# Routed experts in half tiles: two experts per visit on two column tiles, the second one's weights gathered from memory, the two choices added at the end

## The chip, the cores and the metric

One core of a Trainium2 chip runs the whole program. The metric is device microseconds of one execution. Three runs of the kernel before took 361.09, 361.18 and 364.83 us, median 361.18 us. One more execution was recorded by the profiler.

## The reference, cut to what matters

The input is `x` of shape (4, 256, 256): 4 sequences of 256 tokens with 256 channels, 1,024 tokens in all. A first block (a bidirectional decaying scan, two 256x256 gates and a linear recurrence) gives `x1`. A second scan gives the rows `xt` that a feed-forward layer with experts reads; its output is added to `x1`:

```
logits = xt @ w_router.T                        # 1024 x 8
scores = sigmoid(logits); topk_w, topk_i = top_k(scores, 2); topk_w /= sum(topk_w)
gate = silu(xt @ wg[e].T); up = xt @ wu[e].T    # per expert e of 8: 256 -> 640
y[e] = (gate * up) @ wd[e].T                    # 640 -> 256
out  = sum over the two chosen experts of topk_w * y[e]
out += the same form with 2 shared experts, weight 1, for every token
```

Everything is float32. Each token has two chosen experts, so there are 2,048 (token, expert) pairs, and which expert gets how many is known only while the program runs.

## The kernel before

**Scans and shared experts.** The four sequences go through the scans on VectorE and ScalarE one after the other (0 to about 150 us). TensorE meanwhile does the gates and the two shared experts. `BASE` (x1 plus the shared experts) is stored to `out` by SyncE. Expert weights live in the SBUF tensor `WE`, 10 slots of 3,840 columns (2,560 for gate and up, 1,280 for down). Four routed experts are loaded early; the other four slots serve as scratch space for the scans and are loaded at 140 to 163 us.

**Routing.** VectorE turns the scores into a slot number for each of the 2,048 pairs. Slots are sorted by expert, and each expert's slots are padded to whole tiles of 128, so that there are at most 16 + 7 = 23 tiles (`NTILES`). GpSimd scatters the rows of `XR` (256 channels, first choice, two weights, token number) into the DRAM buffer `slots` by 16 indirect DMAs of 128 rows (line 423). `slots` was filled with zero rows ahead, so an unused slot is a zero row that is added to a dummy row of `out`.

**Visits.** A visit handles one tile of 128 slots, all of one expert; all 23 are always made. SyncE loads the slot rows (line 355). TensorE transposes them (`slot_x`, line 1103), multiplies by gate and up with the 128 slots as the stationary operand and the weights as the moving one (`gate_up`, line 1114: blocks of 512, 512 and 256 columns, two contraction halves each), transposes the 128x640 activation (`act_t`, line 1123), and multiplies by down (`down`, line 1130: 5 instructions of 256 columns). ScalarE does silu (line 613) and two copies, VectorE the product (line 940) and the weighting (line 947). GpSimd adds the 128 rows to `out` by an indirect DMA that accumulates in memory (line 432); each waits for the one before it. TensorE's order for visit t is: transpose the slots of t+1, transpose the activation of t-1, gate and up of t, down of t-1.

The trace has two hardware matmuls, each with a weight load of its own (PEld), for each float32 matmul of the program: 12 for gate and up of a visit, 10 for down. A transpose is one.

Of the kernel before, what the change touches and what calls it, by code (L numbers as in the profile page):

```python
# [19 lines left out]
ALU = mybir.AluOpType  # L20
# [18 lines left out]
NTILES = 2 * TT + E - 1  # L39
NPAD = NTILES + 1  # L40
# [11 lines left out]
def build(nc, ctx, xT, fT_d, params, winT, wgateT, wrT, wall, slots, out):  # L52
# [129 lines left out]
    s_turn = sem("turn")  # L182
# [6 lines left out]
    Z1 = sb("z_first", [P, CC, T])  # L189
# [5 lines left out]
    ACTS = sb("shared_act", [P, NSH, IC, T])  # L195
    TG = sb("tanh_gate", [P, 2, T])
    TGG = sb("gate_times_tanh", [P, 2, T])
    WIN = sb("w_in", [P, 2, CC, C])
# [10 lines left out]
    WT = sb("slot_weight", [P, NPAD])  # L209
    WM = sb("slot_weight_tmp", [P, NPAD])  # L210
    TK = sb("slot_token", [P, NPAD])
# [12 lines left out]
    CMP = sb("compare", [P, NPAD, E])  # L224
# [5 lines left out]
    EJF = sb("tile_expert", [P, NPAD])  # L230
    EJI = sb("tile_expert_i", [P, NPAD], I32)
    WS = sb("weight_sum", [P, TT])
    IOE = sb("iota_e", [P, TT, E])
    IO128 = sb("iota_128", [P, E, E])
    IOJ = sb("iota_tiles", [P, NPAD, E])
# [48 lines left out]
    dead = WE[:, E, :]  # L284
# [26 lines left out]
    def _(sp):  # L311
# [14 lines left out]
        sp.dma_start(slot_v, ZROW[:, :].unsqueeze(1).to_broadcast([P, NPAD, ROW])).then_inc(s_slots_init, 16)  # L326
        sp.dma_start(out[NTOK:NTOK + P, :], ZROW[:, 0:C]).then_inc(s_out_stored, 16)
# [22 lines left out]
        with sp.Fori(1, NPAD // 2) as h:  # L350
            for p in range(2):
                t = sp.snap(2 * h + p)
                sp.wait_ge(s_xt_done, t - 1)
                sp.wait_ge(s_w_done, t - 1)
                sp.dma_start(XS[:, p:p + 1, :], tiles[:, bass.ds(t, 1), :]).then_inc(xs[p], 16)

    @block.gpsimd
    def _(pool):
# [14 lines left out]
        g.iota(ZROW[:, ROW - 1:ROW], [[0, 1]], base=NTOK, channel_multiplier=1, **exact).then_inc(s_zrow, 2)  # L373
        g.iota(XR[:, :, ROW - 1], [[P, TT]], base=0, channel_multiplier=1, **exact).then_inc(s_tokc, 1)
        g.iota(IOE[:, :, :], [[0, TT], [1, E]], base=0, channel_multiplier=0, **exact).then_inc(s_tri1, 1)
        g.iota(IO128[:, :, :], [[0, E], [P, E]], base=0, channel_multiplier=0, **exact).then_inc(s_tri1, 1)
        g.iota(IOJ[:, :, :], [[1, NPAD], [0, E]], base=0, channel_multiplier=0, **exact).then_inc(s_tri1, 1)
# [42 lines left out]
        for k in range(2):  # L420
            for tt in range(TT):
                j = k * TT + tt
                g.indirect_dma_start(slots, bass.IndirectOffsetOnAxis(SLI[:, j:j + 1], axis=0),  # L423
                                     XR[:, tt, :], None).then_inc(s_rows_done, 16)

        def accumulate(t, p, first=False):
            pool.wait_ge(s_y_done, t + 1)
            if not first:
                pool.wait_ge(s_acc, 16 * t)
            pool.sem_inc(s_turn, 1)  # L430
            pool.wait_ge(s_out_stored, 16 * (B + 1))
            g.indirect_dma_start(out, bass.IndirectOffsetOnAxis(TI[:, p:p + 1], axis=0), YB[:, p, :],  # L432
                                 None, compute_op=ALU.add).then_inc(s_acc, 16)

        accumulate(0, 0, first=True)
        with pool.Fori(0, NTILES // 2) as h:
            for k in range(2):
                accumulate(2 * h + (1 + k), (1 + k) % 2)
        pool.wait_ge(s_acc, 16 * NTILES)

# [12 lines left out]
    def _(act):  # L453
# [170 lines left out]
        with act.Fori(0, NTILES // 2) as h:  # L624
            for k in range(2):
                t = act.snap(2 * h + (1 + k))
                p = (1 + k) % 2
                act_t(t - 1)
                slot_x(t + 1, 1 - p)
                silu(t, p, False)  # L630
# [3 lines left out]
    def _(dve):  # L634
# [223 lines left out]
        dve.wait_ge(s_tri1, 4)  # L858
# [29 lines left out]
        v.tensor_tensor(CMP[:, 0:E, :], INC[:, :, TT - 1:TT].to_broadcast([P, E, E]), IO128[:, :, :],  # L888
                        ALU.is_gt).then_inc(s_r_cmp, 1)
        dve.wait_ge(s_r_cmp, 1)  # L890
        v.tensor_reduce(NT[:, :], CMP[:, 0:E, :], AX_X, ALU.add).then_inc(s_r_red, 1)
# [5 lines left out]
        v.tensor_scalar(ST[:, :], ST[:, :], float(P), -1.0, ALU.mult, ALU.add).then_inc(s_r_ct, 1)  # L897
# [13 lines left out]
        v.tensor_tensor(CMP[:, :, :], IOJ[:, :, :], CT[:, :].unsqueeze(1).to_broadcast([P, NPAD, E]),  # L911
# [5 lines left out]
        dve.wait_ge(s_r_ejm, 1)  # L917
        v.tensor_copy(EJI[:, :], EJF[:, :]).then_inc(s_ej_done, 1)
        for c in range(NSH * IC):
            shared_act(M, c)  # L920
# [4 lines left out]
        def weights(t, p, loads):  # L925

            dve.wait_ge(xs[p], loads)
            c1 = (slice(t, t + 1) if isinstance(t, int) else bass.ds(t, 1))
            v.tensor_scalar(WM[:, c1], XS[:, p, C:C + 1], EJF[:, c1], XS[:, p, C + 2:C + 3], ALU.is_equal,
                            ALU.mult).then_inc(s_w0_done, 1)  # L930
            v.tensor_copy(TK[:, c1], XS[:, p, C + 3:C + 4])
            dve.wait_ge(s_w0_done, t + 1)
            v.tensor_tensor(WT[:, c1], WM[:, c1], XS[:, p, C + 1:C + 2], ALU.add).then_inc(s_w_done, 1)

        def gate_up(t, p, first):
            dve.wait_ge(s_sg_done, t + 1)
            dve.wait_ge(s_up_done, t + 1)
            if not first:
# [3 lines left out]
        def weighted(t, p, wait_acc):  # L942
            dve.wait_ge(s_dn_done, t + 1)
            if wait_acc:
                dve.wait_ge(s_acc, 16 * (t - 1))
            c1 = (slice(t, t + 1) if isinstance(t, int) else bass.ds(t, 1))
            v.tensor_scalar(YB[:, p, :], psGU[p][:, GU:GU + C], WT[:, c1], None, ALU.mult)  # L947
            v.tensor_copy(TI[:, p:p + 1], TK[:, c1]).then_inc(s_y_done, 1)  # L948

        weights(0, 0, 16)  # L950
        gate_up(0, 0, True)

        for t in (1, 2):
            weights(t, t % 2, 16 * (t // 2 + 1))
            gate_up(t, t % 2, False)
            weighted(t - 1, (t - 1) % 2, False)
        with dve.Fori(1, NTILES // 2) as h:
            for k in range(2):
                t = dve.snap(2 * h + (1 + k))
                p = (1 + k) % 2  # L960

                weights(t, p, (h + (1 + k)) * 16)
                gate_up(t, p, False)
                weighted(t - 1, 1 - p, True)
        weighted(NTILES - 1, (NTILES - 1) % 2, True)

    @block.tensor
    def _(pe):
# [126 lines left out]
        def expert(t):  # L1095
            c1 = (slice(t, t + 1) if isinstance(t, int) else bass.ds(t, 1))
            return pe.value_load(EJI[0:1, c1], min_val=0, max_val=E - 1)

        def slot_x(t, p, loads):
            pe.wait_ge(xs[p], loads)  # L1100
# [5 lines left out]
        def gate_up(t, p, wait_y):  # L1106
            e = expert(t)
            pe.wait_ge(s_xst_done, t + 1)
            for b0 in range(0, GU, 512):
                if b0 == 1024 and wait_y:  # L1110
# [91 lines left out]
```

## Time and profile before

| | |
|---|---|
| median of three runs | 361.18 us |
| the profiled execution's own time | 361.75 us |
| its span | 360.0 us |
| TensorE busy in the span | 87%, matmuls x1337 |
| TensorE busy from 182 to 347 us | 164.21 of 165.00 us |
| VectorE / ScalarE / GpSimd busy | 52% / 35% / 19% |
| DMA traffic | 35.28 MB, mean 98 GB/s |

The span has three parts. Up to about 156 us the scans on VectorE and ScalarE set the pace. From 156 to 182 us the 16 scatters on GpSimd do, with TensorE busy on the last shared expert work and on filler matmuls. From 182 us to the end TensorE's visits do, in an unbroken stream at the full clock. Busy times of matmuls overlap with their neighbours, so that the spacing of the pieces in the chain of waits, not the mean duration, says what one costs.

### The profile page before, as it was taken

What the parts mean: (1) busy time and instruction counts of PE and PEld (TensorE: products, weight loads), DVE (VectorE), ACT (ScalarE), POOL (GpSimd) and SP (SyncE); (2) the same over time, 40 slices, a digit from 0 to 9 for tenths busy, and PEclk for the clock granted to TensorE, in tenths of its full rate; (3) what the DMA queues carried; (4) which work ended last, traced back from release to release, by engine and by line L of the source; (5) the groups of instructions that cost most, each with busy time, mean ns of one, the idle gap of its engine ahead of it and who ended that gap; (6) DMA issues with size and microseconds to landing.
All of it is one profiled execution on the core that took longest, in us unless ns stands there. A gap on an engine that the chain in (4) does not pass through costs nothing.

```text
span 360.0 us, 4708 instructions
## 1 busy us (share of the span) xinstructions
PE 311.9 (87%) x1337; PEld 235.5 (65%) x1338; DVE 187.7 (52%) x428; ACT 127.3 (35%) x234; POOL 69.7 (19%) x82
## 2 busy tenths in 40 slices
PE   0363959998998898899989999999999999999980
PEld 0242848876877687788846676667766776677660
DVE  5989889888999899684011123212222222122220
ACT  6043735865676567112041212221222222222210
POOL 5815000000000000057401111311131113111221
PEclk9996998999999999999999999999999999999996
DMA  8999930000000002995311311231123112321121
GB/s 257 441 338 366 426 163 0 0 31 0 0 0 29 0 1 92 391 375 212 103 46 30 46 29 29 42 46 30 29 42 45 30 29 34 50 33 29 29 24 20
DMA packets 15356, 35.28 MB, mean 98 GB/s; under 512 B 1649, under 2 KB 13041, under 8 KB 14065
## 3 DMA queue, kind: packets, MB, share of 16 engines
q1 hardware_dynamic: 11120, 29.86, 23.2%
q0 software_dynamic: 4080, 5.15, 9.4%
q10 hardware_dynamic: 144, 0.14, 0.3%
q8 instruction: 5, 0.08, 0.1%
q14 instruction: 7, 0.05, 0.0%
HBM read 25.62 MB, written 9.52 MB: 98 GB/s over the span
## 4 chain that ended last, share of the span: by engine, by line
PE 49%; DVE 24%; issue 8%; POOL 8%; ACT 6%; DMA 3%; DVEq 0%; ACTq 0%; SPq 0%; POOLq 0%
PE ps L1114 28%; PE ps L1130 13%; POOL slots L423 4%; DVE sb_weights L685 4%; DVE sb_weights L688 4%; PE ps L1123 3%; PE ps L1018 2%; DVE sb_weights L697 2%; DVE sb_gate_times_tanh L761 1%; PE ps L1103 1%; DVE sb_weights L718 1%; DVE sb_weights L702 1%; ACT L491 1%; ACT sb_z_first L493 1%; ACT sb_z_first L491 1%
## 5 line engine op out<-in xcount | busy, mean ns | idle before, releaser
L1114 PE MATMUL ps<-sb_weights,sb_slot_x_t 128*128 x276 | 102.8, 522 | 0.8 <-ACT sb_slot_x_t L621 0.7
L1114 PEld LDWEIGHTS ps<-sb_weights,sb_slot_x_t 128*128 128x128 f32 x276 | 50.7, 190 | 46.3 <-issue 45.2
L1018 PE MATMUL ps<-sb_x_t,sb_weights 128*128 128x256 f32 x320 | 73.0, 387 | 7.5 <-DVE sb_shared_act L767 7.5
L1018 PEld LDWEIGHTS ps<-sb_x_t,sb_weights 128*128 128x128 f32 x320 | 61.4, 194 | 17.3 <-DVE sb_shared_act L767 9.1
L940 DVE TENSOR_TENSOR sb_weights<-sb_weights,ps 128x640 f32<-128x640 f32 x23 | 18.9, 821 | 91.9 <-PE ps L1114 91.9
L432 POOL DMA_INDIRECT out<-sb_weights,sb_slot_token_idx x23 | 35.8, 1555 | 142.0 <-DVE sb_slot_token_idx L948 139.1
L1130 PE MATMUL ps<-sb_weights 128*128 x230 | 53.5, 380 | 0.9 <-ACT sb_weights L617 0.9
L1130 PEld LDWEIGHTS ps<-sb_weights 128*128 128x128 f32 x230 | 43.7, 190 | 6.9 <-issue 1.1
L1029 PE MATMUL ps<-sb_weights,sb_shared_act 128*128 128x256 f32 x160 | 37.0, 384 | 4.2 <-DVE sb_shared_act L767 4.2
L423 POOL DMA_INDIRECT slots<-sb_x_rows,sb_slot_idx x16 | 15.6, 977 | 128.6 <-DVE sb_slot_idx L909 124.0
L617 ACT COPY sb_weights<-ps 128x640 f32<-128x640 f32 x23 | 15.9, 692 | 69.5 <-PE ps L1123 69.5
L1029 PEld LDWEIGHTS ps<-sb_weights,sb_shared_act 128*128 128x128 f32 x160 | 29.9, 190 | 10.3 <-DVE sb_shared_act L767 6.6
L613 ACT ACTIVATE sb_weights<-ps 128x640 f32<-128x640 f32 x23 | 16.2, 703 | 56.9 <-PE ps L1114 56.9
L1037 PE MATMUL ps<-sb_weights,sb_ident 128*128 128x256 f32 x28 | 9.8, 523 | 23.2 <-DVE sb_weights L708 15.1
L947 DVE TENSOR_SCALAR sb_weights<-ps,sb_slot_weight 128x256 f32<-128x256 f32 x23 | 11.1, 484 | 34.5 <-PE ps L1130 34.5
L543 ACT ACTIVATE sb_tanh_gate<-ps 128x256 f32<-128x256 f32 x40 | 14.4, 377 | 34.3 <-PE ps L1018 17.7
L1037 PEld LDWEIGHTS ps<-sb_weights,sb_ident 128*128 128x128 f32 x28 | 7.5, 277 | 24.7 <-issue 14.8
L761 DVE SCALAR_TENSOR_TENSOR sb_gate_times_tanh<-sb_tanh_gate,ps 128x256 f32<-128x256 f32 x40 | 16.5, 413 | 4.9 <-ACT sb_tanh_gate L543 4.9
L688 DVE TENSOR_TENSOR_SCAN sb_weights<-sb_weights 128x515 f32<-128x515 f32 x16 | 18.8, 1216 | 0.4
L685 DVE TENSOR_TENSOR_SCAN sb_weights<-sb_weights 128x515 f32<-128x515 f32 x16 | 18.7, 1209 | 0.0
L767 DVE TENSOR_TENSOR sb_shared_act<-sb_gate_times_tanh,ps 128x256 f32<-128x256 f32 x40 | 16.8, 419 | 1.1
L1123 PE MATMUL ps<-sb_ident,sb_weights 128*128 128x128 f32 x115 | 16.4, 273 | 0.8 <-DVE sb_weights L940 0.8
(149 smaller groups left out, 292.7 us busy)
## 6 DMA issues: line engine op xcount, KB each, us to landing
sb_weights<-wall SPq DMA_DIRECT2D x10, 1920.0 KB, 14.0
slots<-sb_zero_row SPq DMA_DIRECT2D x1, 3120.0 KB, 26.1
sb_slot_rows<-slots SPq DMA_DIRECT2D x24, 130.0 KB, 2.1
out<-sb_base_rows SPq DMA_DIRECT2D x4, 256.0 KB, 2.1
sb_weights<-fT SPq DMA_DIRECT2D x1, 768.0 KB, 5.9
sb_weights<-xT SPq DMA_DIRECT2D x1, 768.0 KB, 7.3
out<-sb_weights,sb_slot_token_idx POOLq DMA_INDIRECT x23, 3.8
sb_weights<-fT SPq DMA_DIRECT2D x1, 256.0 KB, 3.5
```

Source lines behind the costliest of these rows:

```text
L423: g.indirect_dma_start(slots, bass.IndirectOffsetOnAxis(SLI[:, j:j + 1], axis=0), XR[:, tt, :], None).then_inc(s_rows_done, 16)
L432: g.indirect_dma_start(out, bass.IndirectOffsetOnAxis(TI[:, p:p + 1], axis=0), YB[:, p, :], None, compute_op=ALU.add).then_inc(s_acc, 16)
L685: last = v.tensor_tensor_scan(SBK[:, k, ::-1], D[L][:, ::-1], EK[:, k, ::-1], 0.0, ALU.mult, ALU.add)
L688: last = v.tensor_tensor_scan(SF[:, k, :], D[L], EK[:, k, :], 0.0, ALU.mult, ALU.add)
L761: v.scalar_tensor_tensor(TGG[:, c % 2, :], TG[:, c % 2, :], 1.0, PS[:, c % 4, 0:T], ALU.add, ALU.mult).then_inc(s_tgg_done, 1)
L940: v.tensor_tensor(GA, SG, psGU[p][:, I:2 * I], ALU.mult).then_inc(s_ga_done, 1)
L1018: last = mm(PS[:, c % 4, g * T:(g + 1) * T], WE[:, E + j, a0:a0 + P], X2T[:, hc, :], start=(hc == 0), stop=(hc == CC - 1))
L1029: last = mm(psB[:, tt * C:(tt + 1) * C], ACTS[:, j, ic, tt * P:(tt + 1) * P], WE[:, E + j, a0:a0 + C], start=False, stop=(j + tt + ic == N ...
L1037: mm(PS[:, 0, 0:T], IDENT[:, :], XA[:, 0, 0:T], start=True, stop=True)
L1114: last = mm(psGU[p][:, b0:b0 + n], XST[:, p, hc, :], wflat[:, bass.ds(e * WCOLS + (hc * GU + b0), n)], start=(hc == 0), stop=(hc == CC - 1))
L1123: last = nc.tensor.transpose(psA[:, ic * P:(ic + 1) * P], GA[:, ic * P:(ic + 1) * P], IDENT[:, :])
L1130: last = mm(psGU[p][:, GU:GU + C], GAT[:, ic * P:(ic + 1) * P], wflat[:, bass.ds(e * WCOLS + (DOWN + ic * C), C)], start=(ic == 0), stop=( ...
```

## The change

Each expert's slots are now padded to halves of 64. There are at most 32 + 7 = 39 halves, two of which make one visit: 20 visits instead of 23. The two halves of a visit may belong to two experts. So every matmul of gate, up and down becomes two: slots 0 to 63 go to the first 64 columns of the array and PSUM partitions 0 to 63, with the weights of the first half's expert out of `WE` as before; slots 64 to 127 go to the other 64 columns and partitions 64 to 127, with weights out of a gather buffer. These buffers are filled for every visit by two indirect DMAs that GpSimd issues: 128 rows of 10,240 bytes (`second_gate_up`) and 128 rows of 5,120 bytes (`second_down`). Of each there are two buffers, laid over memory that is dead by then (the gate matrices with `Z1`, shared expert 0, part of the shared activation). A first choice is accumulated into row `token` of `out`, a second choice into row `1024 + token` (zeroed ahead), and one last DMA adds the second thousand rows to the first. The loops over visits on all engines are unrolled. VectorE gets a few small instructions more in the routing and one more per visit.

```diff
-NTILES = 2 * TT + E - 1
-NPAD = NTILES + 1
+HALF = P // 2
+NHALF = 2 * NTOK // HALF + E - 1
+NTILES = (NHALF + 1) // 2
...
-        sp.dma_start(out[NTOK:NTOK + P, :], ZROW[:, 0:C]).then_inc(s_out_stored, 16)
+        sp.dma_start(out[NTOK:2 * NTOK + P, :].rearrange("(j p) c -> p j c", p=P),
+                     ZROW[:, 0:C].unsqueeze(1).to_broadcast([P, TT + 1, C])).then_inc(s_out_stored, 16)
...
+        def second_gate_up(t):
+            g.indirect_dma_start(WBG[t % 2], None, wall_gu,
+                                 bass.IndirectOffsetOnAxis(GI[:, t:t + 1], axis=0)).then_inc((s_bg_a, s_bg_b)[t % 2], 16)
+        def second_down(t):
+            g.indirect_dma_start(WBD[t % 2], None, wall_dn,
+                                 bass.IndirectOffsetOnAxis(GI[:, t:t + 1], axis=0)).then_inc((s_bd_a, s_bd_b)[t % 2], 16)
...
+        for tt in range(TT):
+            scatter_rows(0, tt)
+        pool.wait_ge(s_gi, 1)
+        pool.wait_ge(s_gate_i, B)
+        pool.wait_ge(s_rc1, B)
+        second_gate_up(0)
+        for tt in range(TT):
+            scatter_rows(1, tt)
+        pool.wait_ge(s_gu_done, (B - 1) * NSH * IC + IC)
+        second_gate_up(1)
+        pool.wait_ge(s_down_done, B)
+        second_down(0)
+        second_down(1)
+        for t in range(NTILES):
+            if t + 2 < NTILES:
+                pool.wait_ge(s_up_done, t + 1)
+                second_gate_up(t + 2)
+            if t:
+                if t + 1 < NTILES:
+                    pool.wait_ge(s_dn_done, t)
+                    second_down(t + 1)
+                accumulate(t - 1)
+        accumulate(NTILES - 1)
         pool.wait_ge(s_acc, 16 * NTILES)
+        pool.dma_start(out[0:NTOK, :], out[NTOK:2 * NTOK, :], accum_op=ALU.add,
+                       max_dma_last_dim=4096).then_inc(s_comb, 16)
...
             pe.wait_ge(s_xst_done, t + 1)
+            pe.wait_ge(bg[p], 16 * (t // 2 + 1))
             for b0 in range(0, GU, 512):
...
-                    last = mm(psGU[p][:, b0:b0 + n], XST[:, p, hc, :], wflat[:, bass.ds(e * WCOLS + (hc * GU + b0), n)],
+                    a0 = hc * GU + b0
+                    mm(psGU[p][0:HALF, b0:b0 + n], XST[:, p, hc, 0:HALF], wflat[:, bass.ds(e * WCOLS + a0, n)],
+                       start=(hc == 0), stop=(hc == CC - 1))
+                    last = mm(psGU[p][HALF:P, b0:b0 + n], XST[:, p, hc, HALF:P], WBG[p][:, a0:a0 + n],
                               start=(hc == 0), stop=(hc == CC - 1))
...
             for ic in range(IC):
-                last = mm(psGU[p][:, GU:GU + C], GAT[:, ic * P:(ic + 1) * P],
-                          wflat[:, bass.ds(e * WCOLS + (DOWN + ic * C), C)], start=(ic == 0), stop=(ic == IC - 1))
+                a0 = ic * C
+                mm(psGU[p][0:HALF, GU:GU + C], GAT[:, ic * P:ic * P + HALF],
+                   wflat[:, bass.ds(e * WCOLS + (DOWN + a0), C)], start=(ic == 0), stop=(ic == IC - 1))
+                last = mm(psGU[p][HALF:P, GU:GU + C], GAT[:, ic * P + HALF:(ic + 1) * P],
+                          WBD[p][:, a0:a0 + C], start=(ic == 0), stop=(ic == IC - 1))
```

How the order of instructions moves on TensorE, around the end of gate and up and the start of down of a visit. Before:

```order
L1114 MATMUL ps<-sb_weights,sb_slot_x_t 128x256
L1097 TENSOR_LOAD sb_tile_expert_i
L1097 ISA x2
L1130 ISA [waits att_done]
L1130 MATMUL ps<-sb_weights 128x256
L1130 ISA
L1130 MATMUL ps<-sb_weights 128x256
```

After:

```order
L1165 MATMUL ps<-sb_weights,sb_slot_x_t 64x256
L1167 MATMUL ps<-sb_weights,sb_slot_x_t 64x256
L1146 TENSOR_LOAD sb_half_expert_i
L1146 ISA x2
L1185 ISA [waits second_down_a,att_done]
L1185 MATMUL ps<-sb_weights 64x256
L1187 MATMUL ps<-sb_shared_act,sb_weights 64x256
L1185 ISA
L1185 MATMUL ps<-sb_weights 64x256
L1187 MATMUL ps<-sb_shared_act,sb_weights 64x256
```

Each matmul has become a pair, first tile then second tile, with half as many output rows and as many columns streamed; down also waits for its gather.

GpSimd, from the first scatter on. Before:

```order
L423 DMA slots<-sb_x_rows,sb_slot_idx 3072x260 [waits xr,slots_init,xrc,sl_done]
L423 DMA slots<-sb_x_rows,sb_slot_idx 3072x260 x15
L432 DMA out<-sb_weights,sb_slot_token_idx 1152x256 [waits y_done,out_stored]
L436 UNCONDITIONAL_BRANCH
L436 ISA
L429 ISA [waits y_done]
L432 DMA out<-sb_weights,sb_slot_token_idx 1152x256 [waits acc,out_stored]
```

After:

```order
L445 DMA slots<-sb_x_rows,sb_slot_idx 2560x260 [waits xr,slots_init,xrc,sl_done]
L445 DMA slots<-sb_x_rows,sb_slot_idx 2560x260 x7
L449 DMA sb_w_in_and_z_first<-wall_gu,sb_second_rows 128x2560 [waits rc1,gate_i,second_rows]
L445 DMA slots<-sb_x_rows,sb_slot_idx 2560x260 x8
L449 DMA sb_weights<-wall_gu,sb_second_rows 128x2560 [waits gu_done]
L453 DMA sb_shared_act<-wall_dn,sb_second_rows 128x1280 [waits down_done]
L453 DMA sb_weights<-wall_dn,sb_second_rows 128x1280
L449 DMA sb_w_in_and_z_first<-wall_gu,sb_second_rows 128x2560 [waits up_done]
L449 DMA sb_weights<-wall_gu,sb_second_rows 128x2560 [waits up_done]
L453 DMA sb_shared_act<-wall_dn,sb_second_rows 128x1280 [waits dn_done]
L461 DMA out<-sb_weights,sb_slot_token_idx 2176x256 [waits out_stored,y_done]
```

One gather stands in the middle of the scatters, three behind them, and in each visit a gather for gate and up and one for down stand ahead of the accumulating DMA.

## Rows read from the trace of the kernel before

**Rows 1.** Chain of waits, from the routing to the second visit: start us, us, what.

```profile
156.08 1.22 POOL slots L423
157.31 0.30 issue
157.61 0.97 POOL slots L423
...
175.32 2.53 DMA slots<-sb_x_rows,sb_slot_idx
...
178.24 2.29 DMA sb_slot_rows<-slots
...
181.75 4.57 PE ps L1114 x12
...
187.29 0.77 PE ps L1123 x5
188.07 4.56 PE ps L1114 x12
```

**Rows 2.** Chain of waits, one visit in the middle, and the last full one.

```profile
264.84 2.16 PE ps L1130 x10
267.00 0.22 PE ps L1103 x2
267.22 0.55 PE ps L1123 x5
267.76 4.30 PE ps L1114 x12
...
344.28 2.17 PE ps L1130 x10
```

**Rows 3.** Busy time by window: window, length, each engine's busy us; PEclk, DMA share, GB/s.

```profile
0.00:36.00 36.00, 11.96 (x38) 9.47 (x40) 30.43 (x49) 13.51 (x26) 18.34 (x43) 0.91 0.99 351
...
145.00:163.00 18.00, 17.29 (x91) 15.19 (x91) 13.17 (x69) 3.63 (x9) 5.40 (x6) 1.00 0.98 377
...
182.00:347.00 165.00, 164.21 (x655) 110.49 (x654) 40.37 (x133) 38.65 (x68) 32.67 (x21) 1.00 0.23 36
```

**Rows 4.** Timeline, start of gate and up in one visit: start us, us, engine, line, operation.

```profile
267.49 0.30 PEld L1114 LDWEIGHTS ps<-sb_weights,sb_slot_x_t 128*128 128x128 f32 x2
267.60 4.46 PE L1114 MATMUL ps<-sb_weights,sb_slot_x_t 128*128 x12
268.03 0.19 PEld L1114 LDWEIGHTS ps<-sb_weights,sb_slot_x_t 128*128 128x128 f32 x1 [0.24 <-issue]
268.46 0.19 PEld L1114 LDWEIGHTS ps<-sb_weights,sb_slot_x_t 128*128 128x128 f32 x1 [0.24 <-issue]
```

**Rows 5.** Page, costliest groups, the weight loads of the visits: busy us, mean ns.

```profile
L1114 PEld LDWEIGHTS ps<-sb_weights,sb_slot_x_t 128*128 128x128 f32 x276 | 50.7, 190 | 46.3 <-issue 45.2
L1130 PEld LDWEIGHTS ps<-sb_weights 128*128 128x128 f32 x230 | 43.7, 190 | 6.9 <-issue 1.1
```

**Rows 6.** Timeline, the shortest matmuls of the program (8 columns).

```profile
146.57 0.96 PE L997 MATMUL ps<-sb_w_router,sb_x_t 128*128 128x8 f32 x8
```

**Rows 7.** Timeline and chain of waits, the end of the program.

```profile
348.01 3.74 DMA out<-sb_weights,sb_slot_token_idx
...
350.72 0.14 DVE L948 CAST sb_slot_token_idx<-sb_slot_token 128x1 uint32<-128x1 f32 x1
352.54 1.55 POOL L432 DMA_INDIRECT out<-sb_weights,sb_slot_token_idx  x1 [2.98 <-DMA out<-sb_weights,sb_slot_token_idx]
```

**Rows 8.** Page, DMA queues: packets, MB, share of 16 engines' span.

```profile
q1 hardware_dynamic: 11120, 29.86, 23.2%
q0 software_dynamic: 4080, 5.15, 9.4%
```

**Rows 9.** Page, DMA issues: count, KB each, median us from issue to landing.

```profile
sb_weights<-wall SPq DMA_DIRECT2D x10, 1920.0 KB, 14.0
...
sb_slot_rows<-slots SPq DMA_DIRECT2D x24, 130.0 KB, 2.1
...
out<-sb_weights,sb_slot_token_idx POOLq DMA_INDIRECT x23, 3.8
```

More of the change, by code:

```diff
@@ L38 @@
 DOWN = CC * GU
-NTILES = 2 * TT + E - 1
-NPAD = NTILES + 1
+HALF = P // 2
+NHALF = 2 * NTOK // HALF + E - 1
+NTILES = (NHALF + 1) // 2
+NHP = 2 * NTILES
+HPE = NTOK // HALF
 SEG = T + 1
@@ L49, with build @@
 EXP_LIM = float(np.exp(np.float32(LIM)))
-def build(nc, ctx, xT, fT_d, params, winT, wgateT, wrT, wall, slots, out):
+def build(nc, ctx, xT, fT_d, params, winT, wgateT, wrT, wall, wall_gu, wall_dn, slots, out):
     def sem(name):
@@ L349, in _ @@
         sp.dma_start(out_v[:, B - 1, :, :], BASE[:, :, :]).then_inc(s_out_stored, 16)
[L350 to L355, printed above, removed]
+        for t in range(2, NTILES):
+            sp.wait_ge(s_xt_done, t - 1)
+            sp.wait_ge(s_w_done, t - 1)
+            sp.dma_start(XS[:, t % 2, :], tiles[:, t, :]).then_inc(xs[t % 2], 16)
     @block.gpsimd
@@ L419, in _, with scatter_rows @@
         pool.wait_ge(s_slots_init, 16)
[L420 to L426, printed above, removed]
+        def scatter_rows(k, tt):
+            j = k * TT + tt
+            g.indirect_dma_start(slots, bass.IndirectOffsetOnAxis(SLI[:, j:j + 1], axis=0),
+                                 XR[:, tt, :], None).then_inc(s_rows_done, 16)
@@ L427, in accumulate @@
+        def second_gate_up(t):
[4 more added lines that the diff above has]
+                                 bass.IndirectOffsetOnAxis(GI[:, t:t + 1], axis=0)).then_inc((s_bd_a, s_bd_b)[t % 2], 16)
+        def accumulate(t):
             pool.wait_ge(s_y_done, t + 1)
-            if not first:
+            if t:
@@ L429, in accumulate @@
                 pool.wait_ge(s_acc, 16 * t)
-            pool.sem_inc(s_turn, 1)
             pool.wait_ge(s_out_stored, 16 * (B + 1))
-            g.indirect_dma_start(out, bass.IndirectOffsetOnAxis(TI[:, p:p + 1], axis=0), YB[:, p, :],
+            g.indirect_dma_start(out, bass.IndirectOffsetOnAxis(TI[:, t % 2:t % 2 + 1], axis=0), YB[:, t % 2, :],
                                  None, compute_op=ALU.add).then_inc(s_acc, 16)
[L435 to L438, printed above, removed]
+        for tt in range(TT):
+            scatter_rows(0, tt)
@@ L623, in _ @@
         silu(0, 0, True)
[L624 to L630, printed above, removed]
+        for t in range(1, NTILES):
+            act_t(t - 1)
+            if t + 1 < NTILES:
+                slot_x(t + 1, (t + 1) % 2)
+            silu(t, t % 2, False)
         act_t(NTILES - 1)
@@ L917, in _ @@
         dve.wait_ge(s_r_ejm, 1)
+        halves = EJF[:, :].rearrange("p (t h) -> p h t", h=2)
+        v.tensor_scalar(GIF[:, :], halves[:, 1, :], float(P), PIO[:, 0:1], ALU.mult, ALU.add).then_inc(s_r_gi, 1)
+        dve.wait_ge(s_r_gi, 1)
+        v.tensor_copy(GI[:, :], GIF[:, :]).then_inc(s_gi, 1)
         v.tensor_copy(EJI[:, :], EJF[:, :]).then_inc(s_ej_done, 1)
+        for h in range(2):
+            last = v.tensor_copy(EJV[h * HALF:(h + 1) * HALF, :], halves[h * HALF:(h + 1) * HALF, h, :])
+        last.then_inc(s_ejv, 1)
         for c in range(NSH * IC):
@@ L950, in _ @@
[L950 to L964, printed above, removed]
@@ L965, in _ @@
-        weighted(NTILES - 1, (NTILES - 1) % 2, True)
+            v.tensor_scalar(YB[:, p, :], psGU[p][:, GU:GU + C], WT[:, t:t + 1], None, ALU.mult)
+            dve.wait_ge(s_tk_done, t + 1)
+            v.tensor_copy(TI[:, p:p + 1], TK[:, t:t + 1]).then_inc(s_y_done, 1)
+        dve.wait_ge(s_ejv, 1)
+        for t in range(NTILES):
+            weights(t, t % 2)
+            gate_up(t, t % 2)
+            if t:
+                weighted(t - 1, (t - 1) % 2)
+        weighted(NTILES - 1, (NTILES - 1) % 2)
@@ L1176, in weights @@
         return np.concatenate([gu, dn], axis=2)
+    routed = weights(L0_ffn_wg, L0_ffn_wu, L0_ffn_wd)
     arrays = {
```

138 lines of the change are left out of this document (77 added, 61 removed).

## The prediction

> **What bounds the kernel now.** I read the busy table by window first, to find the stage that the change touches, then the chain of waits there, then the timeline inside one visit, then the DMA tables.
> From 182 to 347 us TensorE is busy 164.21 of 165.00 us at the full clock (1.00), while the DMA engines are busy 0.23 of the time [rows 3]. The reader is to see that nothing but TensorE sets the pace there.
> The chain of waits has a visit as 2.16 us of down, 0.22 and 0.55 us of transposes and 4.30 us of gate and up, 7.22 us in all, with no wait in it; the same numbers come at the start and the end of the stage [rows 2]. From 181.75 us on, 22 such periods and the first visit's and the last one's ends make up the stage.
> Ahead of it the chain runs through GpSimd: 16 scatters, 0.97 us each with 0.30 us between them, then a landing of 2.53 us and a slot load of 2.29 us [rows 1]. Behind it stand the last accumulating DMA and the end of the program [rows 7].
>
> **The change part by part.**
> *Three visits fewer.* 3 x 7.22 = 21.7 us go, if a visit costs what it did.
>
> *Pairs on two column tiles.* Per visit 22 hardware matmuls become 44, of as many columns each. The first tile's stream alone takes the old 4.30 + 2.16 = 6.46 us; the question is how much of the second one's 6.46 us lies beside it. No row of this trace has two tiles, so the bounds are: nothing more per visit (all beside it), and 6.46 us more (one after the other).
> I take nearly all beside it, with one loss. The program's order is first tile high part, first tile low part, second tile high part, second tile low part. The rows show matmuls that start in program order and a weight load that starts as the matmul before it starts (267.60 against the next loads at 268.03 and 268.46, one matmul of 0.43 us apart) [rows 4]. If that order holds across tiles, the second tile starts when the first tile's low part starts and stays one matmul of 0.43 us behind until down has ended. That adds 0.43 us per visit, 8.6 us over 20; the other end for this term is 0.
>
> *Switching between whole-array transposes and column tiles.* It happens twice per visit: transposes to gate and up, and down to transposes. The nearest row is a restart of TensorE: the five transposes that had waited for VectorE at 187.29 us take 0.77 us instead of the usual 0.55 us [rows 1, 2], 0.22 us for filling and for a weight load that nothing hides. I take 0.15 us per switch, between 0 and 0.22 and nearer to that row since the array must change over with nothing running: 2 x 0.15 x 20 = 6.0 us, ends 0 and 8.8.
> The Trainium skill, TensorEngine Tiling, Key Properties, says that a change of tiling mode drains the engine, while a change of tile does not. No run here shows a mode change yet; without that rule the sum would be 6.0 us lower.
>
> *Weight loads.* 44 loads of 64 columns replace 22 of 128; 128 columns take 190 ns [rows 5] and lie under matmuls of 0.21 or 0.43 us. At half of that each they fit. The shortest matmuls here come 8 in 0.96 us, 0.12 us each [rows 6]; down with 20 in 2.16 us has 0.108 us for each. At 0.12 us it would grow by 0.24 us, at half of it by nothing. I take nothing; this is part of a rival's price.
>
> *The gathers.* Per visit 128 x 15,360 bytes, 1.97 MB. Plain loads of the same weights moved 377 GB/s with the engines 0.98 busy, and 351 GB/s at the start of the program [rows 3], so 5.2 to 5.6 us. What the DMA engines do already is 0.23 x 7.22 = 1.7 us per visit. That makes 6.9 to 7.3 us in a visit of 7.22 + 0.43 + 0.30 = 7.95 us: hidden, with 0.65 us of cover or more. Gate and up's gather for visit t+2 is issued when gate and up of t ends, and needed after two downs, two sets of transposes and one gate and up, 2 x 2.16 + 2 x 0.77 + 4.30 = 10.2 us later; 5.6 us of traffic and 3.8 us to landing [rows 9] fit barely. On GpSimd three issues stand in a visit, 1.27 + 1.27 + 1.55 = 4.1 us [rows 1, 7], under 7.95; the accumulating DMA now stands behind both gathers, but its reader (the reuse of the `YB` buffer) is two visits away. Cost nothing.
>
> *The start.* The gather among the scatters pushes the last scatter back by one issue, 1.27 us [rows 1]; its 1.31 MB and the next gather's share the engines with the scatters' landing and the first slot load (2.29 us). I take 2.5 us in all, ends 0.5 (the waits beside it hide most) and 6 (the slot load waits for a whole gather, 1.31 MB at 377 GB/s = 3.5 us, besides). The larger zero fill of `out` (1.05 MB more, less 0.5 MB of `slots`) lies under the scans, far from any reader. VectorE's small routing instructions after the slot numbers run beside the scatters; filler matmuls cover the rest.
>
> *The last addition.* After the last accumulate the program now waits for a DMA of 1,024 rows of 1 KB from memory to memory that reads both sides. Nothing hides it. The accumulate of 128 rows takes 3.74 to 3.8 us from issue to landing [rows 7, 9]. The other 0.92 MB take 2.5 us at the hardware queue's 357 GB/s (29.86 MB in 0.232 x 360.0 us) and 6.1 us at the software queue's 152 GB/s (5.15 MB in 0.094 x 360.0 us) [rows 8], with issue some 6.3 to 11 us. I take 8 us, between the two since accumulation reads twice but these rows are longer.
>
> *Sum.* -21.7 + 8.6 + 6.0 + 2.5 + 8.0 = +3.4 us on the profiled execution's own 361.75 us, so 365.2 us. The median of the runs is 0.6 us below that execution, so 364.6 us; I say 365 us. The least the same terms allow is -21.7 + 0.5 + 6.3 = -14.9 (347 us), the most +12.7 (374 us).
>
> **Rivals.**
> *A. The overlap is complete and switching is nearly free.* The second tile does not trail, or its tail lies under what follows: for it, loads already run ahead of matmuls [rows 4]; against it, the order of the two parts. With 2 us of switching, 1.5 at the start and 7 for the addition: 361.75 - 21.7 + 10.5 = 350.5, some 350 us. This is the case on the faster side, and it decides once a visit costs less than about 7.6 us.
>
> *B. Weight loads come into the open.* If a load is issued only when the matmul ahead of it starts [rows 4], the load for the other tile cannot be done early, and each change of tile shows one: 22 per visit. At half of 190 ns that is 2.1 us per visit, 42 us: 407 us. Ends: 0.06 us each (391 us) and 0.19 us (449 us). It speaks for it that this is the literal reading of the rows; against it, that a tile that is free has nothing for its load to wait for.
>
> *C. The gathers set the pace.* The point is 1.97 MB in 7.95 - 1.7 = 6.25 us, 315 GB/s. For it: indirect traffic on the software queue had only 152 GB/s here, at 1 KB per packet [rows 8]; against it, rows of 10 and 5 KB, as the weight loads have. At 152 GB/s a visit takes 12.9 + 1.7 = 14.6 us, and the program 498 us; at 235 GB/s, the geometric middle to 364, it takes 10.1 us and the program 408 us.
>
> *D. The column tiles do not run beside each other*, so that the change does not do what it says: 6.46 us more per visit instead of 0.43, 365.2 + 20 x 6.03 = 486 us.
> The Trainium skill, TensorE: Matmul & The Clock Gate, Part 3, gives three column tiles of 32 columns at N=512 as 2.38 times as fast as one after the other. By that rate, 0.79 per tile, 12.9 us of matmuls would take 8.1 us instead of my 6.89, an estimate of 25 us more (390 us); no run here shows it yet.
>
> **How the numbers follow.** Chances: forecast 0.38, A 0.20, B 0.17 (the skill's partial rate falls in here), C 0.11, D 0.12, something else (fetching the much longer unrolled program, or TensorE's clock after the longer wait at the start) 0.02. About 1%, 3.6 us, is what a measurement can tell from no change, so the bounds are 357.6 and 364.8 us. Of the forecast's 0.38 I put 0.08 below, 0.12 within and 0.18 above; A gives 0.19 to faster and 0.01 within; the others are slower. That makes faster 0.27, same 0.13, slower 0.60. The range of 348 to 415 us leaves out D, the dear halves of B and C, and the best of A: some 0.24 to 0.2. The likeliest case's own range is 353 to 374 us.
>
> **What would show each step.** A visit in the chain of waits: 7.9 to 8.0 us for the forecast, 7.2 to 7.5 for A, 9 or more for B with gaps the length of a weight load, 14 for D. In the timeline the second tile's matmuls start 0.43 us behind the first tile's, and 12 pairs of gate and up take 4.7 us. For C the DMA share is 0.95 or more and TensorE waits for the gathers; for the forecast the share is 0.85 to 0.92. The first gate and up starts at about 184 us. The last addition takes 6 to 11 us behind the last accumulate. The prediction is wrong if the second tile's stream does not lie beside the first, or if gathers of 10 KB rows run below 315 GB/s.

## The result, and the profile after

The changed kernel takes 367.55 us (median of four runs, 366.47 to 368.27), the kernel before beside it 361.47 us. The ratio is 1.0145 with a 95% interval of 1.0079 to 1.0211, so it is slower, by 0.8 to 2.1%. Ratios here come from the means of the executions in the usual state, and leave out one in experiment 5 and three in experiment 6 that ran slow at a lower clock. The prediction was 365 us, within 348 to 415 us, with slower the likeliest verdict (0.60). The profiled execution took 368.27 us, 3.1 us more than the 365.2 us of the sum.

The chain of waits of the changed kernel, at the start of the visits (start us, us, what; L1133 and L1165 are the first transposes and the first tile's gate and up):

```profile
176.82 2.67 DMA slots<-sb_x_rows,sb_slot_idx
...
179.88 7.83 DMA sb_slot_rows<-slots
...
187.75 0.70 PE ps L1133 x2
...
189.04 1.11 PE ps L1165
190.16 0.84 PE ps L1165
191.01 0.84 PE ps L1165
...
196.37 0.77 PE ps L1176 x5
...
197.25 0.64 PE ps L1165
```

Against [rows 1], the last scatter is issued 1.5 us later, and the slot load that took 2.29 us takes 7.83 us. That load shares the DMA engines with three gathers issued at 178.09, 179.37 and 180.63 us. The first gate and up starts at 189.04 us instead of 181.75 us, and its matmuls of 512 columns come 0.84 us apart, twice the usual 0.42 us. The busy table by window shows the granted clock there, 0.50, the lower of the two levels:

```profile
189.00:192.00 3.00, 2.96 (x8) 1.03 (x10) 0.00 (x0) 1.63 (x2) 0.00 (x0) 0.50 0.44 131
...
200.00:340.00 140.00, 137.57 (x934) 69.58 (x932) 34.20 (x127) 30.52 (x54) 62.57 (x53) 1.00 0.85 281
```

Its second line is the stage of the visits: TensorE is still busy nearly all the time, and the DMA engines are now busy 0.85 of it, against 0.23 in [rows 3].

The timeline inside gate and up (L1165 is the first tile, L1167 the second):

```profile
261.95 0.59 PE L1165 MATMUL ps<-sb_weights,sb_slot_x_t 128*64 x1
261.95 0.14 PEld L1165 LDWEIGHTS ps<-sb_weights,sb_slot_x_t 128*64 128x64 f32 x1 [0.29 <-issue]
261.96 0.59 PE L1167 MATMUL ps<-sb_weights,sb_slot_x_t 128*64 128x512 f32 x1
261.96 0.14 PEld L1167 LDWEIGHTS ps<-sb_weights,sb_slot_x_t 128*64 128x64 f32 x1
262.38 0.38 PE L1165 MATMUL ps<-sb_weights,sb_slot_x_t 128*64 x1
```

The two tiles' matmuls start 0.01 us apart, and the next pair 0.43 us later. That is the pace of one matmul in [rows 4]: the second tile costs nothing, and does not trail. The weight loads are side by side too.

The chain of waits over some visits (L1152 and L1176 are the transposes):

```profile
265.94 0.55 PE ps L1176 x5
266.80 6.52 DMA sb_slot_rows<-slots
273.36 0.44 PE ps L1152 x2
...
312.12 0.37 PE ps L1152 x2
312.49 0.55 PE ps L1176 x5
313.04 0.57 PE ps L1165
...
319.64 0.37 PE ps L1152 x2
...
327.16 0.37 PE ps L1152 x2
```

Where nothing is waited for, a visit takes 7.52 us (312.12, 319.64, 327.16), against 7.22 us in [rows 2]. The 0.30 us more lie at the two changes between whole array and column tiles: 0.37 instead of 0.22 us for the first transposes, and 0.57 us to the second gate and up matmul instead of 0.42 us. In six other visits the slot rows arrive late. From the second gate and up to the last, 18 periods take 138.1 us, 7.67 us each in the mean.

The list of DMA issues points to the cause (to be read against [rows 9]); experiments 3 and 7 test it:

```profile
sb_slot_rows<-slots SPq DMA_DIRECT2D x20, 130.0 KB, 6.3
...
out<-out POOLq DMA_DIRECT2D x1, 1024.0 KB, 8.3
...
sb_w_in_and_z_first<-wall_gu,sb_second_rows POOLq DMA_INDIRECT x10, 6.4
```

A slot load lands in 6.3 us instead of 2.1 us. The gathers land in 6.3 to 7.2 us (medians of the four buffers), and TensorE never waits for one. The accumulates behind them take 6.4 us instead of 3.8 us.

The end, in the chain of waits:

```profile
347.33 3.77 DMA out<-sb_weights,sb_slot_token_idx
351.10 0.29 issue
351.39 1.02 POOL out L488
```

The last addition is issued at 351.39 us and lands 8.3 us later, at 359.7 us; the span ends at 366.5 us. There are 6.8 us behind the last landing. In the kernel before, the last accumulate went out at 352.54 us [rows 7] and landed 3.8 us later, and 3.7 us were left to the end.

**Where the time went**, between the two profiled spans (366.5 against 360.0 us):

| piece | before | after | difference |
|---|---|---|---|
| to the first gate and up | 181.75 | 189.04 | +7.3 |
| first to second gate and up | 6.32 | 8.21 | +1.9 |
| second to last gate and up | 151.9 (21 periods) | 138.1 (18 periods) | -13.8 |
| last gate and up to the last token number written | 10.7 | 11.0 | +0.3 |
| from there to the end | 9.3 | 20.1 | +10.8 |
| sum | | | +6.5 |

### The profile page after: what moved, and what is told of

Its sections match the earlier page's. It is cut to its first block, busy times and chain, and to the rows that moved or that the text cites. A ratio compares the mean times of both kernels' runs of the same rounds, so it can differ in the third digit from the quotient of the medians.

```text
span 366.5 us, 4982 instructions
## 1 busy us (share of the span) xinstructions
PE 299.7 (82%) x1688; PEld 200.3 (55%) x1688; DVE 185.3 (51%) x434; ACT 122.2 (33%) x224; POOL 106.0 (29%) x122
## 3 DMA queue, kind: packets, MB, share of 16 engines
q1 hardware_dynamic: 11056, 29.85, 21.7%
## 4 chain that ended last, share of the span: by engine, by line
PE 34%; DVE 24%; DMA 16%; issue 8%; POOL 7%; ACT 6%; DVEq 0%; ACTq 0%; SPq 0%; POOLq 0%
PE ps L1165 18%; DMA sb_slot_rows<-slots 13%; PE ps L1185 8%; DVE sb_weights L737 4%; POOL slots L445 4%; DVE sb_weights L734 4%; PE ps L1176 3%; PE ps L1066 2%; PE ps L1152 2%; DVE sb_weights L746 2%; DVE sb_gate_times_tanh L810 1%; DVE sb_weights L767 1%; DVE sb_weights L751 1%; ACT L542 1%; ACT sb_w_in_and_z_first L544 1%
## 5 line engine op out<-in xcount | busy, mean ns | idle before, releaser
L1165 PE MATMUL ps<-sb_weights,sb_slot_x_t 128*64 x240 | 92.0, 534 | 0.7 <-ACT sb_slot_x_t L672 0.6
L1165 PEld LDWEIGHTS ps<-sb_weights,sb_slot_x_t 128*64 128x64 f32 x240 | 31.7, 139 | 54.2 <-issue 51.3
L1185 PE MATMUL ps<-sb_weights 128*64 x200 | 46.5, 379 | 0.9 <-ACT sb_weights L668 0.9
L1167 PE MATMUL ps<-sb_w_in_and_z_first,sb_slot_x_t 128*64 128x512 f32 (+1 forms) x120 | 46.9, 542 | 0.0
L1167 PE MATMUL ps<-sb_weights,sb_slot_x_t 128*64 128x512 f32 (+1 forms) x120 | 45.1, 525 | 0.0
L461 POOL DMA_INDIRECT out<-sb_weights,sb_slot_token_idx x20 | 32.2, 1610 | 14.3 <-DVE sb_slot_token_idx L1005 7.9
L668 ACT COPY sb_weights<-ps 128x640 f32<-128x640 f32 x20 | 13.8, 692 | 65.6 <-PE ps L1176 65.6
L1185 PEld LDWEIGHTS ps<-sb_weights 128*64 128x64 f32 x200 | 27.3, 137 | 15.3 <-issue 1.1
L1085 PE MATMUL ps<-sb_weights,sb_ident 128*128 128x256 f32 x28 | 11.3, 586 | 23.3 <-DVE sb_weights L757 15.3
L1187 PE MATMUL ps<-sb_weights 128*64 128x256 f32 x100 | 23.3, 380 | 0.0
L1187 PE MATMUL ps<-sb_shared_act,sb_weights 128*64 128x256 f32 x100 | 23.2, 379 | 0.0
L449 POOL DMA_INDIRECT sb_w_in_and_z_first<-wall_gu,sb_second_rows x10 | 9.7, 970 | 34.8 <-PE ps L1167 34.5
```

Of the source, the lines that this page charges most:

```text
L461: g.indirect_dma_start(out, bass.IndirectOffsetOnAxis(TI[:, t % 2:t % 2 + 1], axis=0), YB[:, t % 2, :], None, compute_op=ALU.add).then_inc ...
L1085: mm(PS[:, 0, 0:T], IDENT[:, :], XA[:, 0, 0:T], start=True, stop=True)
L1165: mm(psGU[p][0:HALF, b0:b0 + n], XST[:, p, hc, 0:HALF], wflat[:, bass.ds(e * WCOLS + a0, n)], start=(hc == 0), stop=(hc == CC - 1))
L1167: last = mm(psGU[p][HALF:P, b0:b0 + n], XST[:, p, hc, HALF:P], WBG[p][:, a0:a0 + n], start=(hc == 0), stop=(hc == CC - 1))
L1185: mm(psGU[p][0:HALF, GU:GU + C], GAT[:, ic * P:ic * P + HALF], wflat[:, bass.ds(e * WCOLS + (DOWN + a0), C)], start=(ic == 0), stop=(ic == ...
L1187: last = mm(psGU[p][HALF:P, GU:GU + C], GAT[:, ic * P + HALF:(ic + 1) * P], WBD[p][:, a0:a0 + C], start=(ic == 0), stop=(ic == IC - 1))
```

## The experiments

Line numbers differ by a few between the kernels.

**1. Without the last addition.**

```diff
-        pool.dma_start(out[0:NTOK, :], out[NTOK:2 * NTOK, :], accum_op=ALU.add,
-                       max_dma_last_dim=4096).then_inc(s_comb, 16)
-        pool.wait_ge(s_comb, 16)
```

> The last DMA, which adds the rows of the second choices, is left out, so out holds the first choices alone. Theory: it costs what the changed kernel's end has more than the end before: last row number written to end of the span 20.1 us against 9.3 us, 10.8 us, of which 8.3 us are its landing; the time falls from 367.5 to about 357 us. Rival: its landing of 8.3 us is all of it, the other 2.5 us belong to the unrolled program's end; then the time falls to about 359 us and the tail behind the last landing stays near 6.8 us instead of the 3.7 us of the kernel before.

Measured: 360.89 us against 361.81 us, ratio 0.9975 (0.9933 to 1.0016), which is 6.7 us less than the changed kernel; the spans differ by 7.4 us. The last accumulate is issued at 348.79 us and lands 3.6 us later, near 352.4 us, the end is at 359.1 us: a tail of 6.7 us. So the rival is right. The last addition costs its landing, and 3 us of the tail have another cause. (This execution reached its last gate and up 1.35 us later than the changed kernel did, which is why its span is shorter by 7.4 us and not by more than 8.)

**2. Slot loads first.**

```diff
         pool.wait_ge(s_gu_done, (B - 1) * NSH * IC + IC)
+        pool.wait_ge(s_xs_a, 16)
+        pool.wait_ge(s_xs_b, 16)
         second_gate_up(1)
```

> The gathers behind the scatters wait until the first two slot loads have landed. Theory: the first gate and up started at 189.0 us instead of 181.75 us, and ran at half the clock for some 3 us, because three gathers (2.6 MB) were in flight beside the first slot loads (landing 7.8 us instead of 2.3 us). The slot loads then land in 2.3 to 3 us, gate and up starts at about 183.5 us and at the full clock, and the program takes about 359 to 360 us. Rival: the delay is that of the scatters behind the gather (one issue more, a slower landing) and the new waits for the gathers; then gate and up starts at 187 us or later, or the second visit waits for its gather, and no more than 2 us are gained.

Measured: 368.88 us, ratio 1.0174 (1.0095 to 1.0253). Nothing was gained, though the first two slot loads did land in time. The chain of waits of this kernel:

```profile
180.58 2.31 DMA sb_slot_rows<-slots
...
184.82 9.34 DMA sb_slot_rows<-slots
...
194.39 0.66 PE ps L1154 x2
195.05 1.07 PE ps L1178 x5
196.12 1.04 PE ps L1167
```

The first slot loads land in 2.31 us and gate and up starts at 184.2 us at the full clock, near the 183.5 us of the theory. But the same three gathers now stand in front of the third slot load, whose transposes TensorE's order puts ahead of everything of the second visit. It lands after 9.34 us and TensorE idles 5.7 us, again with half the clock behind it (1.04 us for a matmul of the second visit). The cause was named rightly; the wait moved one load further.

**3. No gathers.** The calls of both gathers and TensorE's waits for them are taken out, and both buffers lie over shared expert 0's weights.

> No gather is issued and none is waited for; the second tile reads shared expert 0's weights, so its half of each visit is not the reference's. Theory: a visit is 6.46 us of matmuls side by side, 0.77 us of transposes and 0.30 us of switching, 7.52 us, and the rest of the 7.67 us per visit seen is waiting for slot loads that stand behind gathers in the DMA engines. So every visit takes 7.52 us, slot loads land in 2.1 us, and the first gate and up starts at 182 us. In all 9 us at the start and 2.7 us in the visits go: 355 to 356 us. Rival: column tiles themselves cost the excess (7.67 us stays), and then 358 us or more.

Measured, in one run: 352.98 us beside 361.81 us. The chain of waits has only TensorE in the visits:

```profile
194.53 0.37 PE ps L1146 x2
194.90 0.55 PE ps L1169 x5
...
202.05 0.37 PE ps L1146 x2
...
209.57 0.37 PE ps L1146 x2
...
217.09 0.37 PE ps L1146 x2
```

Every visit takes 7.52 us, gate and up starts at 181.55 us, and slot loads land in 2.1 us. So the gathers are the cause of the late start and of the waits in the visits. Of the 15.3 us by which the span is shorter than the changed kernel's, about 9 lie at the start and 2.8 in the visits (18 x 0.15). The tail behind the last landing is 3.6 us (last addition issued at 339.13 us, 8.5 us to landing, end at 351.2 us), 3.2 us less. That last part had not been expected.

**4. One tile after the other in the program.**

```diff
             for ic in range(IC):
                 a0 = ic * C
                 mm(psGU[p][0:HALF, GU:GU + C], GAT[:, ic * P:ic * P + HALF],
                    wflat[:, bass.ds(e * WCOLS + (DOWN + a0), C)], start=(ic == 0), stop=(ic == IC - 1))
+            for ic in range(IC):
+                a0 = ic * C
                 last = mm(psGU[p][HALF:P, GU:GU + C], GAT[:, ic * P + HALF:(ic + 1) * P],
                           WBD[p][:, a0:a0 + C], start=(ic == 0), stop=(ic == IC - 1))
```

and the same in each block of gate and up.

> In each block of gate and up, and in down, all matmuls of the first tile are written ahead of all of the second tile. Theory: the tiles run beside each other only as far as the order alternates, since matmuls start in program order: a block of 512 columns (4 matmuls per tile) takes 7 matmul times instead of 4 or the two tiles overlap only at the seams; gate and up grows from 4.3 us to 7 us or more, down from 2.16 to 3.9 us, the program to some 440 to 470 us. Rival: each tile has a queue of its own, the order in the program does not matter, and the time stays at 367 to 370 us.

Measured, in one run: 392.36 us. Neither theory holds. The timeline of down (L1187 first tile, L1191 second tile), and of the start of the next gate and up (L1165 and L1169):

```profile
264.09 1.67 PE L1187 MATMUL ps<-sb_weights 128*64 x7
...
265.39 0.43 PE L1191 MATMUL ps<-sb_weights 128*64 128x256 f32 x1
...
265.60 0.38 PE L1187 MATMUL ps<-sb_weights 128*64 x1
...
266.09 1.67 PE L1191 MATMUL ps<-sb_weights 128*64 128x256 f32 x7
...
268.61 0.64 PE L1165 MATMUL ps<-sb_weights,sb_slot_x_t 128*64 x1
...
268.62 0.64 PE L1169 MATMUL ps<-sb_weights,sb_slot_x_t 128*64 128x512 f32 x1
```

The seven matmuls of the first row start 0.215 us apart, from 264.09 to 265.38 us; the eighth is the one at 265.60 us. The second tile's first one, at 265.39 us, so starts with the first tile's seventh, although three more of the first tile (the eighth to the tenth) are ahead of it in the program. Six of the first tile run alone, four run side by side, and six of the second tile are alone: 16 matmul times of 0.215 us, 3.45 us, instead of 10 and 2.16 us. In gate and up a tile has only four in a row before the order changes. There the second tile's first matmul starts 0.01 us behind the first tile's first, again past three, and nothing is lost. The visit grows from 7.52 to 8.86 us, nearly all of it in down. So TensorE starts a matmul of the other tile past matmuls that still wait for theirs, but not past many: three in both places.

**5. Four slot buffers.** Slot rows are loaded four visits ahead, and the gathers behind the scatters wait for the first four loads.

```diff
-XS = sb("slot_rows", [P, 2, ROW])
+XS = sb("slot_rows", [P, 4, ROW])
...
+        for x in XSEM:
+            pool.wait_ge(x, 16)
         second_gate_up(1)
```

> Four slot-row buffers instead of two, so that slot rows are loaded four visits ahead, and the gathers behind the scatters wait for the first four slot loads. Theory: the time lost at the start (7.3 us later, 1.8 us at half the clock) and the 0.15 us per visit above 7.52 us have one cause, slot loads that share the DMA engines with gathers and are loaded too late for a landing of 6 to 9 us; with the loads ahead both go: first gate and up at about 184.2 us at the full clock, visits of 7.52 us, program at about 358 us. Rival: the wait moves once more, now to the gather for the second visit, which is issued later (gate and up of the second visit needs it 6 us after), or the gathers as such cost the time; then the second visit starts several us late again and the time stays above 363 us.

Measured: 361.58 us, ratio 0.9950 (0.9913 to 0.9987), against the 358 us expected. The first gate and up starts at 183.34 us at the full clock. The visits take 7.52 us although slot loads still land in 6.3 us; loading ahead removes those waits. At the start the rival came true in part:

```profile
180.74 2.22 DMA sb_slot_rows<-slots
...
183.79 7.74 DMA sb_weights<-wall_gu,sb_second_rows
...
191.76 1.07 PE ps L1171
```

The second visit waits for its gather until 191.5 us. TensorE's group for this line shows 2.1 us idle for it, and half the clock after it.

**6. Both first gathers among the scatters.** As 5, but `second_gate_up(1)` follows `second_gate_up(0)` between the 8th and the 9th scatter.

> As the four-buffer kernel, but the gate and up gathers of the first two visits both stand between the 8th and 9th scatter, and only the down gathers wait for the slot loads. Theory: their 2.6 MB move while TensorE still has shared expert work and the scatters are short of bandwidth only for a while; the last scatter is one issue (1.27 us) later than before, the first gate and up starts at 184 to 185 us, no gather is waited for: 357 to 359 us, a little faster than the kernel before. Rival: the scatters queue behind 2.6 MB and the slot loads start late: first gate and up at 187 us or later, 361 us or more.

Measured: 361.64 us is the median of the seven executions that enter the ratio (362.75 us that of all ten), ratio 0.9971 (0.9926 to 1.0017), so no difference is shown, where 357 to 359 us had been expected. The profiled execution (361.37 us) has the first gate and up at 184.82 us and no wait for a gather, as the theory had it. Four pairs of its matmuls run at half the clock: the granted clock is 0.72 from 184 to 188 us, after 3.7 us in which TensorE had nothing but four transposes to do.

**7. No gathers for down.** As 3, for down alone.

> Only the gather for down is left out (0.66 MB of 1.97 MB per visit); the second tile's down uses shared expert 0's weights, so its half of each visit is not the reference's. Theory: slot loads land faster (about 4 us instead of 6.3 us), most of the slot waits in the visits go, and the start is about 4 us earlier: 361 to 363 us. The tail behind the last landing was 3.6 us without gathers and 6.8 us with 40 of them; if it goes by their number it is now about 5.2 us, if it is there or not there, 6.8 us.

Measured, in one run: 361.04 us. Slot loads land in 3.6 us in the median, all visits in the chain take 7.52 us, and gate and up starts at 186.7 us. The last addition is issued at 345.94 us and lands 8.1 us later, the span ends at 359.2 us: a tail of 5.2 us, between 3.6 and 6.8, as the count of GpSimd's DMAs would have it.

**8. The whole array in 20 visits.** As 3, with one matmul over 128 columns instead of each pair.

> No gathers, and each matmul is one over all 128 columns again with the first half's expert, so the second half of each visit is not the reference's; still 20 visits, unrolled. Theory: the 0.30 us that a visit of 7.52 us has above the old 7.22 us is the switching between whole array and column tiles, 0.15 us each; the visits here take 7.22 us and the program 347 us (353 us less 6 us). Rival: it comes from the doubled number of instructions or the unrolled loop; with the loop unrolled but instructions as before it would be between 7.22 and 7.52 us, and if unrolling is the cause it stays at 7.52 us.

Measured, in one run: 347.36 us. The chain of waits:

```profile
195.34 4.30 PE ps L1158 x12
199.64 2.16 PE ps L1175 x10
201.80 0.22 PE ps L1146 x2
202.02 0.55 PE ps L1167 x5
202.56 0.86 PE ps L1158 x2
```

A visit is 7.22 us again, also in the unrolled loop, and the program takes 5.6 us less than in experiment 3. So the 0.30 us belong to the column tiles and not to the unrolling. This run takes away the tiles and the doubled number of instructions together; that the cost is one of changing, 0.15 us each, rests on where it lies in the chain: at the two changes (0.37 for 0.22 us, 0.57 for 0.42 us) and nowhere between them.

**9. The kernel before, with 40 idle DMAs on GpSimd's queue.**

```diff
+        for i in range(40):
+            pool.dma_start(EXTRA[:, i, :], wall[0][:, i * 16:(i + 1) * 16]).then_inc(s_extra, 16)
+        pool.wait_ge(s_extra, 16 * 40)
         pool.wait_ge(s_sl_done, 1)
```

> The kernel before, with 40 small DMAs more on GpSimd's queue (128 rows of 64 bytes into a tensor that nothing reads), issued and awaited between 40 and 150 us, where GpSimd is idle. Theory: the time from the last landing to the end of the program grows with the number of DMAs that GpSimd issued in the whole program: 3.4 to 3.7 us with 37 to 39, 5.0 us with 57, 6.8 us with 77, so 0.08 us each; the tail here, with 79, is 6.9 us instead of 3.7 us, and the program takes 3.2 us more, 365 us. Rival: the tail goes by the bytes that the gathers moved or by the length of the unrolled program, and then it stays at 3.7 us and the time at 362 us.

Measured, in one run: 365.28 us beside 361.81 us, span 363.6 us. The DMA list, and the end of the chain of waits:

```profile
sb_extra<-wall POOLq DMA_DIRECT2D x40, 8.0 KB, 8.1
...
352.88 1.55 POOL out L437
```

The 40 DMAs are issued from 32 to 54 us. The last accumulate is issued at 352.88 us, where it was at 352.54 us, and lands 3.7 us later. The tail is 7.0 us instead of 3.7 us. (The kernel before by itself gave a few executions of 365 us too, so it is the tail in the trace that shows this, not the single time.) So the tail grows by 0.08 us for each of these DMAs, although they were issued 300 us before the end.

**10. As 6, with ten filler matmuls instead of six** ahead of the first transposes of slot rows.

> The four-buffer kernel with early gathers, with 10 filler matmuls instead of 6 ahead of the first transposes of slot rows, so that TensorE is busy until about 182.6 us instead of 180.8 us. Theory: the idle 2.7 us before the first slot rows are what brought the clock down to half for the 5 matmuls of 0.83 us in the first gate and up; with a shorter idle stretch it stays at full speed, and some 2 us go: 359 to 360 us against the 361 to 362 us of the kernel before. Rival: the stretch of thin work (four transposes, the wait for the copy) still lowers it, and nothing is gained.

Measured: 359.66 us against 361.81 us, ratio 0.9939 (0.9904 to 0.9974). The busy table by window gives the full clock through the start of the visits:

```profile
184.00:188.00 4.00, 2.95 (x14) 1.89 (x12) 0.62 (x4) 1.16 (x3) 0.00 (x0) 1.00 0.49 133
188.00:192.00 4.00, 3.97 (x22) 1.60 (x24) 0.00 (x0) 1.65 (x3) 1.93 (x2) 1.00 0.66 176
```

This is faster than both kernels, by 0.6% than the one before (0.3 to 1.0%). The interval overlaps that of experiment 6, so what the fillers give is shown in the clock and not in the time. Its twelve runs spread from 358.5 to 362.8 us. The profiled one, 362.7 us, is among the longest: its base store of the third sequence goes out at 154.19 us instead of 150.46 us, and from 147 to 153 us its granted clock is 0.50, where the kernel before has 1.00. So its chain starts 3 us late, and comparing single executions to better than that says nothing.

**11. As 10, the last addition in pieces of 8,192 bytes.**

> The same as the kernel with ten fillers, with the last addition in pieces of 8,192 bytes (128 of them) instead of 4,096 bytes (256). Theory: the 8.3 us from issue to landing are bound by bytes (some 5 us of full DMA engines for 1 MB read from two places), so the landing stays within 0.5 us. Rival: they are bound by the number of pieces; then it lands in 6 us or less and the program gains 2 us.

Measured: 359.45 us, ratio 0.9937 (0.9897 to 0.9977), not to be told from 10. The landing is 7.9 us instead of 8.3 us with half the pieces, so the number of pieces hardly counts.

## Why the prediction came out so near, point by point

The sum was 3.1 us short of the profiled execution. That is in part luck: a term of 8.6 us was nothing, and start, slot rows and tail took 15.1 us where the sum had 2.5 us. In the spans, the measured pieces are -21.7 (visits) + 5.4 (switching, 18 periods) + 9.2 (start) + 2.8 (late slot rows) + 8.6 (the addition, from the landing before it to its own) + 3.1 (tail) - 0.9 (the last accumulate no longer waits for the one before it) = +6.5 us.

- **Three visits fewer, -21.7 us: right.** Experiment 8 has the visit at 7.22 us and 20 of them.
- **The second tile's lag, 8.6 us: this step failed.** It took the program's order of high and low parts as the order in which tiles start. The pairs start 0.01 us apart, so the term is 0. Experiment 4 shows why: TensorE passes over waiting matmuls of one tile, three of them there, to start one of the other; in the changed kernel it has to pass over one.
- **Switching, 6.0 us: right**, by 0.15 us each, in line with experiments 3 and 8 (7.52 against 7.22 us, 5.6 us in all). The Trainium skill, TensorEngine Tiling, Key Properties, says that a change of tiling mode drains the engine; the trace agrees, with 0.15 us lost at each change. The Trainium skill, TensorE: Matmul & The Clock Gate, Part 3, has three column tiles of 32 columns at 2.38 times the speed of one after the other; two tiles of 64 columns ran beside each other in full here (pairs 0.43 us apart), so that rate does not carry over to them.
- **The gathers, 0 us as a bound: right; as traffic, not.** They were never late in the visits, and the DMA share of 0.85 is where it was forecast. But they trebled the landing of the small slot loads, 2.1 to 6.3 us, which were not in the list of those who wait: 2.8 us in all, 0.15 us per visit in the mean. Four buffers take it away (experiment 5).
- **The start, 2.5 us: mis-sized, 9.2 us measured**, above the stated end of 6. The mechanism was named (the slot load beside whole gathers), but three gathers stood there, 2.6 MB and not 1.3, and the lower clock after the first slot rows had kept TensorE waiting for 5.0 us, which cost 1.8 us, was put among the mishaps of 0.02.
- **The last addition, 8.0 us: right**, 8.3 us to landing; the time of experiment 1 is 6.7 us lower.
- **Not in the sum: the tail, 3.1 us.** No row of the kernel before could show it, since it has one number of DMAs only; experiment 9 does.

Of the rivals, A had the full overlap right and, at its upper end, the visit (7.5 us), but it put switching at 2 us, for the 5.6 us measured, and the start at 1.5 us; B, C and D did not occur: the loads of both tiles lie under the matmuls, gathers moved their 1.97 MB in each visit of 7.67 us without delay to their readers, and the tiles overlap.

## What to carry to other kernels

Here two float32 matmuls on column tiles of 64 ran in the time of one as long as the program changed tiles at least every four matmuls; with ten in a row the overlap was mostly lost. Each change from column tiles to the whole array cost 0.15 us, and so did each change back. When a change puts large transfers beside a stage, look at the small transfers on its path first, at their landing and not at the share of bandwidth: loading them further ahead took their waits away (experiment 5), while delaying the large ones handed the wait on to the next reader (experiments 2 and 5). Look also at what TensorE does just ahead of a dense stage: with the gap filled, the stage began at the full clock (experiment 10).

## What the runs showed of the hardware that was not expected

- The end of a program takes 0.08 us more for each DMA that GpSimd issued in it: tails of 3.5 to 3.7 us with 37 to 39 DMAs, 5.2 us with 57, 6.7 us with 76, 6.8 us with 77 and 7.0 us with 79. Only the last was made by changing the number alone; what is done in that time is open.
- TensorE starts a matmul of one column tile past waiting ones of the other, three in experiment 4 and never more. Whether the bound is the number of matmuls or of instructions, weight loads among them, was not separated.
- The clock was still granted at half while dense work was already running. In the changed kernel it fell at 186 us, after TensorE had waited 5.0 us and done two transposes; four pairs of matmuls ran at half speed, 1.8 us more. In experiment 6 it fell after 3.7 us with four transposes and the first pairs of gate and up; four pairs ran at half speed.
- An addition of 1 MB from memory to memory took 8.1 to 8.5 us from issue to landing in 256 pieces, and 7.9 us in 128.
